# Differential attention: the slots are blanked in later pieces, the key moves go first

**Trace summary.** One profiled execution on the slowest core, in us unless ns is written; L12 is line 12 of the kernel. 1 busy time (PEld: TensorE's weight loads), 2 busy tenths in 40 slices (PEclk: granted clock), 3 DMA queues, 4 the chain that ended last, 5 costly groups with the idle time before them and its releaser, 6 DMA issues. The chain is left out here.

```text
span 3478.5 us, 112858 instructions
## 1 busy us (share of the span) xinstructions
PE 2856.8 (82%) x44720; PEld 1938.6 (56%) x44720; DVE 2346.2 (67%) x9943; ACT 1517.9 (44%) x4211; POOL 660.2 (19%) x394
## 2 busy tenths in 40 slices
PE   6695772677878756689984898999999999999898
PEld 2322442122222213679952444789888889888566
DVE  6524554677777716666638445788888888888787
ACT  3595541356565622678823333433333333333233
POOL 0000000378887930432200000000000000000110
PEclk8797886799999976889987999655555555555899
DMA  2000003111111024111121100000000000000000
GB/s 74 0 1 13 1 1 109 23 23 22 22 24 21 18 95 156 44 47 51 48 87 49 40 1 1 4 5 5 5 5 5 5 5 5 5 5 5 6 9 11
DMA packets 73620, 91.40 MB, mean 26 GB/s; under 512 B 20054, under 2 KB 63787, under 8 KB 72204
## 3 DMA queue, kind: packets, MB, share of 16 engines
q1 hardware_dynamic: 67712, 73.15, 7.1%
q0 software_dynamic: 3408, 9.34, 0.8%
q10 hardware_dynamic: 1988, 1.77, 0.2%
HBM read 54.96 MB, written 16.67 MB: 21 GB/s over the span
## 5 line engine op out<-in xcount | busy, mean ns | idle before, releaser
L3022 PE MATMUL gru_sums<-gru_keep,gru_u 128*128 128x4 f16 x12288 | 471.1, 166 | 3.4 <-issue 1.3
L3022 PEld LDWEIGHTS gru_sums<-gru_keep,gru_u 128*128 128x128 f16 x12288 | 410.7, 104 | 30.1 <-issue 3.8
L1418 DVE TENSOR_REDUCE diff_mx<-diff_m_ps 128x1 f32<-128x512 f32 x512 | 328.8, 683 | 100.6 <-PE diff_m_ps L1261 97.8
L3022 PE MATMUL gru_sums<-gru_hh_parts,gru_u 128*128 128x4 f16 x8192 | 362.4, 166 | 4.1 <-issue 3.3
L1369 ACT ACTIVATE diff_probs<-diff_s_ps 128x512 f32<-128x512 f32 x512 | 278.0, 595 | 154.5 <-PE diff_s_ps L1252 153.3
L3022 PEld LDWEIGHTS gru_sums<-gru_hh_parts,gru_u 128*128 128x128 f16 x8192 | 297.6, 104 | 4.5 <-issue 3.4
L1473 POOL TENSOR_TENSOR diff_sums<-diff_sums,diff_probs 128x2048 f32<-128x2048 f32 x64 | 289.3, 4520 | 18.3 <-ACT diff_probs L1369 14.6
L3060 ACT ACTIVATE gru_r_factors<-gru_sums 128x8 f32<-128x8 f32 x512 | 92.7, 181 | 420.2 <-PE gru_sums L3022 420.2
L3137 POOL COPY stream_b<-gru_h 128x512 f32 x8 | 8.8, 1097 | 1317.4 <-DVE gru_r_parts L3124 1317.4
L3022 PE MATMUL gru_sums<-gru_take_rests,gru_u 128*128 128x4 f16 x4096 | 254.1, 166 | 0.3 <-DVE gru_take_rests L3079 0.3
L3022 PE MATMUL gru_sums<-gru_r_parts,gru_u 128*128 128x4 f16 x4096 | 190.9, 169 | 31.6 <-DVE gru_r_parts L3100 4.4
(11 more groups left out here) (557 smaller groups left out, 6558.3 us busy)
## 6 DMA issues: line engine op xcount, KB each, us to landing
moe_weights<-in_L_ffn_W SPq DMA_DIRECT2D x16, 1024.0 KB, 12.8
diff_k_twice<-diff_high SPq DMA_DIRECT2D x128, 48.0 KB, 2.2
expert_slots<-diff_blank SPq DMA_DIRECT2D x1, 5031.0 KB, 19.5
stream_a<-expert_slots SPq DMA_DIRECT2D x39, 129.0 KB, 2.1
diff_q_twice<-diff_high SPq DMA_DIRECT2D x256, 16.0 KB, 1.8
moe_weights<-in_L_cond_w_R SPq DMA_DIRECT2D x1, 4096.0 KB, 14.0
moe_both<-expert_pairs SPq DMA_DIRECT2D x4, 1024.0 KB, 9.3
stream_b<-in_x SPq DMA_DIRECT2D x4, 512.0 KB, 8.5
```

The costliest lines, as they stand in the source:

```text
L1418: dve.tensor_reduce(mx[:, i % 2, kt, at:at + 1], m_ps[:, m % 3, :], X_AXIS, ALU.max).then_inc(ph.maxes_ready, 1)
L3022: last = pe.matmul(sums[:, par, g, m * B:(m + 1) * B], part[:, g, c, m * P:(m + 1) * P], state[:, c * B:(c + 1) * B], start=False, stop=(l ...
```

**Starting point.**

| what | us |
|---|---|
| median of 3 runs | 3483.86 (3481.92 to 3491.45) |
| the profiled execution | 3480.36, span 3478.5 |
| prologue of the block, in the trace | 558.8 to 577.4 |
| stream: first and last matmul of the maxima | 617.3 to 1204.9 |
| stream: last matmul of the scores | 1238.6 |
| first indirect write into the slots | 1405.2 |

**Computes.**

```
def _L0_attn_ref(x, q1_w, q2_w, k1_w, k2_w, v_w, c_w, subln_w, lq1, lk1, lq2, lk2, bn_gamma, bn_beta):
    ...
    mean = jnp.mean(x, axis=(0, 1))
    var = jnp.var(x, axis=(0, 1))
    xn = (x - mean) * jax.lax.rsqrt(var + BN_EPS) * bn_gamma + bn_beta
    q1 = _heads(xn @ q1_w.T, B, T, HEAD)
    ...
    att1 = jax.nn.softmax(jnp.einsum('bhtd,bhsd->bhts', q1, k1) * scale, axis=-1)
    att2 = jax.nn.softmax(jnp.einsum('bhtd,bhsd->bhts', q2, k2) * scale, axis=-1)
    lam = jnp.exp(jnp.sum(lq1 * lk1)) - jnp.exp(jnp.sum(lq2 * lk2)) + LAMBDA_INIT
    att = att1 - lam * att2
    y = jnp.einsum('bhts,bhse->bhte', att, v)
    y = y * jax.lax.rsqrt(jnp.mean(y * y, axis=-1, keepdims=True) + RMS_EPS) * subln_w
    ...
    return y @ c_w.T
```

**Patch.** The blanking leaves the head of SyncE's queue: the zeros are written in six pieces, issued ahead of the moves of items 8 to 13, and the goal column ahead of those of item 16, with no wait behind it until the end of the queue. In the prologue the bound over the weights is found ahead of lambda, and ScalarE normalises the first sequence as soon as the affine factors stand, so its tile `xn` is allocated one function further out.

```diff
 AHEAD = 3
 MOVES = 16
+BLANK_FROM, BLANK_PIECES = 8, 6
 
 
 def differential_block(nc, K, io, slots, xcT, x1T):
...
@@ -1104,8 +1106,12 @@
                 dve.wait_ge(ph.affine_loaded, 32)
                 step(dve.tensor_tensor(affine[:, 0, :], affine[:, 1, :], bnw[:, 0, :], ALU.mult))
                 step(dve.tensor_tensor(affine[:, 1, :], affine[:, 0, :], mv[:, :, 0], ALU.mult))
-                step(dve.tensor_tensor(affine[:, 1, :], bnw[:, 1, :], affine[:, 1, :], ALU.subtract))
-
+                dve.tensor_tensor(affine[:, 1, :], bnw[:, 1, :], affine[:, 1, :], ALU.subtract).then_inc(ph.affine_ready, 1)
+
+                dve.tensor_reduce(bounds[:, 1:3], bnw[:, :, :], X_AXIS, ALU.max, apply_absolute_value=True)
+                dve.wait_ge(ph.weights_loaded, 16)
+                dve.tensor_reduce(bounds[:, 0:1], wqk[:, :, :].rearrange("p c n -> p (c n)"), X_AXIS, ALU.max, apply_absolute_value=True
+                                  ).then_inc(ph.bounds_found, 1)
                 dve.wait_ge(ph.small_loaded, 16 * (4 + P // VD))
                 step(dve.tensor_tensor(lam[:, 0::2, :], lam[:, 0::2, :], lam[:, 1::2, :], ALU.mult))
                 ask(dve.tensor_reduce(lamc[:, 0:2], lam[:, 0::2, :], X_AXIS, ALU.add))
@@ -1118,11 +1124,6 @@
                     dve.tensor_copy(rows_of[32 * j:32 * j + 32, 0:2], rows_of[0:32, 0:2])
                 dve.tensor_copy(weigh[0:64, :], ones[0:64, 0:1])
                 dve.tensor_copy(weigh[64:P, :], lamc[64:P, 0:1])
-
-                dve.tensor_reduce(bounds[:, 1:3], bnw[:, :, :], X_AXIS, ALU.max, apply_absolute_value=True)
-                dve.wait_ge(ph.weights_loaded, 16)
-                dve.tensor_reduce(bounds[:, 0:1], wqk[:, :, :].rearrange("p c n -> p (c n)"), X_AXIS, ALU.max, apply_absolute_value=True
-                                  ).then_inc(ph.bounds_found, 1)
                 dve.wait_ge(ph.bounds_turned, 1)
                 step(dve.tensor_reduce(corner[:, 0:1], small_ps[0:3, 0:P], X_AXIS, ALU.max))
                 dve.tensor_scalar(corner[:, 1:4], ident[0:3, 0:3], corner[:, 0:1], None, ALU.mult).then_inc(ph.bounds_reduced, 1)
@@ -1144,20 +1145,29 @@
             def _(act):
                 answer = Answers(act, ph.asked, ph.answered)
                 answer(affine[:, 0, :], affine[:, 1, :], ACT.Sqrt)
+                act.wait_ge(ph.affine_ready, 1)
+                normalize(act, ph, xn, xcT, affine, 0)
                 answer(lamc[:, 2:4], lamc[:, 0:2], ACT.Exp)
         nc.all_engine_barrier()
 
-        diff_stream(nc, ph, ident, ones, rows_of, unit, eps, affine, weigh, wqk, wv, wc, sub, mx, mx_parts, blank, nowhere, slots, xcT, x1T)
+        diff_stream(nc, ph, ident, ones, rows_of, unit, eps, affine, weigh, wqk, wv, wc, sub, mx, mx_parts, blank, nowhere, xn, slots, xcT, x1T)
         ph.rejoin()
 
 
-def diff_stream(nc, ph, ident, ones, rows_of, unit, eps, affine, weigh, wqk, wv, wc, sub, mx, mx_parts, blank, nowhere, slots, xcT, x1T):
+def normalize(act, ph, xn, xcT, affine, b):
+
+    for c in range(DC):
+        last = act.activation(xn[:, b % 2, c, :], xcT[:, c, b * T:(b + 1) * T], ACT.Identity,
+                              bias=affine[:, 1, c:c + 1], scale=affine[:, 0, c:c + 1])
+    last.then_inc(ph.xn_ready, 1)
+
+
+def diff_stream(nc, ph, ident, ones, rows_of, unit, eps, affine, weigh, wqk, wv, wc, sub, mx, mx_parts, blank, nowhere, xn, slots, xcT, x1T):
 
 
 
     with ExitStack() as inner:
         sb = lambda name, shape: inner.enter_context(nc.sbuf_tensor(f"diff_{name}", shape, F32))
-        xn = sb("xn", [P, 2, DC, T])
         half = lambda name, *shape: inner.enter_context(nc.sbuf_tensor(f"diff_{name}", [P, AHEAD + 1, *shape], F16))
         high, low, q_twice, k_twice = half("high", T), half("low", T), half("q_twice", T), half("k_twice", 3, T)
         v = sb("v", [P, 2, TT, H, VD])
@@ -1198,15 +1208,17 @@
         with nc.Block() as block:
             @block.sync
             def _(sp):
-                sp.dma_start(slots.rearrange("(j p) r -> p j r", p=P), blank[:, :].unsqueeze(1).to_broadcast([P, SLOT_TILES, ROW])
-                             ).then_inc(ph.blanked, 16)
-                sp.wait_ge(ph.blanked, 16)
-                sp.dma_start(slots.rearrange("(j p) r -> p j r", p=P)[:, :, GOAL_AT:ROW], nowhere[:, :].unsqueeze(2),
-                             allow_slow_non_contiguous=True
-                             ).then_inc(ph.blanked, 16)
-                sp.wait_ge(ph.blanked, 32)
+                by_tile = slots.rearrange("(j p) r -> p j r", p=P)
                 sp.wait_ge(ph.rows_set, 3)
                 for i in range(ITEMS):
+                    j = i - BLANK_FROM
+                    if 0 <= j < BLANK_PIECES:
+                        lo, hi = SLOT_TILES * j // BLANK_PIECES, SLOT_TILES * (j + 1) // BLANK_PIECES
+                        sp.dma_start(by_tile[:, lo:hi, :], blank[:, :].unsqueeze(1).to_broadcast([P, hi - lo, ROW])).then_inc(ph.blanked, 16)
+                    if j == BLANK_PIECES + 2:
+                        sp.wait_ge(ph.blanked, 16 * BLANK_PIECES)
+                        sp.dma_start(by_tile[:, :, GOAL_AT:ROW], nowhere[:, :].unsqueeze(2), allow_slow_non_contiguous=True
+                                     ).then_inc(ph.blanked, 16)
                     k = i % (AHEAD + 1)
                     sp.wait_ge(ph.high_ready, i + 1)
                     for j in range(4):
@@ -1219,6 +1231,7 @@
                     for j in range(4):
                         k_at = slice(32 * j + HD, 32 * j + 2 * HD)
                         sp.dma_start(k_twice[k_at, k, 0, :], low[k_at, k, :]).then_inc(ph.keys_moved[k], 16)
+                sp.wait_ge(ph.blanked, 16 * (BLANK_PIECES + 1))
                 for k in range(AHEAD + 1):
                     sp.wait_ge(ph.keys_moved[k], MOVES * 16 * (ITEMS // (AHEAD + 1)))
@@ -1346,13 +1359,6 @@
 
             @block.scalar
             def _(act):
-                def normalize(b):
-                    for c in range(DC):
-                        last = act.activation(xn[:, b % 2, c, :], xcT[:, c, b * T:(b + 1) * T], ACT.Identity,
-                                              bias=affine[:, 1, c:c + 1], scale=affine[:, 0, c:c + 1])
-                    last.then_inc(ph.xn_ready, 1)
-
-                normalize(0)
                 grain = act.alloc_register("diff_grain")
                 act.reg_load(grain, unit[:, :].bitcast(I32)[0:1, 2:3])
                 for i in range(-AHEAD, ITEMS + 7):
@@ -1377,7 +1383,7 @@
                                 act.wait_ge(ph.o_turned, i - 2)
                             act.activation(oT[:, (i - 1) % 2, :], o_ps[:, :], ACT.Identity, scale=weigh[:, 0:1]).then_inc(ph.o_taken, 1)
                         if s == 3 and i >= 0 and rel == 1 and i // PAIRS + 1 < B:
-                            normalize(i // PAIRS + 1)
+                            normalize(act, ph, xn, xcT, affine, i // PAIRS + 1)
                         if s == 3 and done_batch is not None and rel == 1:
                             act.wait_ge(ph.squares_ready, PAIRS * (done_batch + 1))
                             act.activation(ms[:, done_batch % 2, 1, :, :], ms[:, done_batch % 2, 0, :, :], ACT.Sqrt, scale=1.0 / VD,
```

More of the change, by code:

```diff
@@ L1027, in differential_block @@
          ph.combined, ph.squared, ph.squares_ready, ph.rooted, ph.factors_ready, ph.y_ready, ph.y_turned, ph.y_taken, ph.mixed, ph.mixed_taken,
-         ph.rows_set, ph.high_ready, ph.max_split, ph.bounds_found, ph.bounds_turned, ph.bounds_reduced, ph.bounds_spread,
+         ph.rows_set, ph.affine_ready, ph.high_ready, ph.max_split, ph.bounds_found, ph.bounds_turned, ph.bounds_reduced, ph.bounds_spread,
          *ph.keys_moved) = ph.semaphores(
@@ L1035, in differential_block @@
             "combined", "squared", "squares_ready", "rooted", "factors_ready", "y_ready", "y_turned", "y_taken", "mixed", "mixed_taken",
-            "rows_set", "high_ready", "max_split", "bounds_found", "bounds_turned", "bounds_reduced", "bounds_spread",
+            "rows_set", "affine_ready", "high_ready", "max_split", "bounds_found", "bounds_turned", "bounds_reduced", "bounds_spread",
             *(f"keys_moved_{k}" for k in range(AHEAD + 1)))
@@ L1057, in differential_block @@
         nowhere = ph.sb("nowhere", [P, SLOT_TILES])
+        xn = ph.sb("xn", [P, 2, DC, T])
         with ExitStack() as brief, nc.Block() as block:
```

**After the run.** Change in run time: -0.83%.

| | us |
|---|---|
| before, 6 runs | 3482.89 (3473.35 to 3491.45) |
| changed, 6 runs | 3456.12 (3452.45 to 3461.15) |
| ratio | 0.9917 (95% interval 0.9901 to 0.9933) |

The kernel is faster by 26.8 us of medians. The profiled execution of the changed kernel took 3461.15 us, its span is 3459.4.

The account below looks back on a forecast made before the run. The prediction took the bound to be the chain headed by item 0's key moves, held behind the blanking in SyncE's queue. 21.9 + 3.3 = about 25 us off 3483.9 gives 3459; it predicted 3458 us, range 3450 to 3466.

Parts of the forecast that it names:

- The hole of 21.9 us: Stage start: item 0's ready high halves wait behind the blanking in SyncE's queue; issuing their moves at once saves 21.9 us.
- The prologue: Before the stream: earlier normalising and the bound over the weights beside lambda save 1.3 + 2 us.
- The six pieces of zeros: Among moves of items 8 to 16: each 3.2 us piece should fit SyncE's 7.7 us wait per item.
- the strongest objection: Pieces delay moves without slack: 6 x 3.2 + 7.7 = 26.9 us come back, time about 3486; slower given 0.01.
- The goal column: Among the moves: its 7.7 us just fills one SyncE wait and may delay one item by a microsecond or two.
- A few microseconds more through a higher clock of TensorE: From the moves to steady state: TensorE's shorter rest could save a few microseconds more if it keeps a higher clock.

**Why the prediction was right, and what it missed.**

The main cause. SyncE's queue began the stream with the blanking of the slots (zeros, a wait, the goal column, a wait), and the moves that the first maxima need came behind it. In the kernel before, the high halves stood 21.9 us before their first move was issued; in the changed kernel 0.09 us. With the blanking's place changed alone, the prologue as before, the first maxima matmul came 21.3 us sooner after the prologue's start (37.2 us against 58.5), and the kernel ran at 0.9947 of the time before (0.9927 to 0.9966). Everything behind inherits this start: from the last scores to the end the traces of the kernel before and of the changed one both have 2240 us.

- The hole of 21.9 us, forecast to vanish: it did, 21.8 of it.
- The prologue, forecast at 3.3 us (2 from the bound over the weights found ahead of lambda, 1.3 from normalising ahead of the barrier): 3.9 in the two traces, as the high halves are ready 21.0 us after its start in place of 24.9. Of this, 2.8 us are the earlier end of the prologue (15.6 us after its start in place of 18.4), and 1.0 lie behind it. The bound over the weights ran at once (the weights had landed), and VectorE's wait for the small loads fell from 3.31 to 1.06 us. These parts do not simply add: with the new prologue alone and the blanking still first, the high halves were ready early too and waited 21.1 us, so the earlier normalising gave nothing. That run still reached its first maxima 5.0 us sooner, 3.1 from the earlier end of the prologue and 1.8 from a shorter blanking.
- The six pieces of zeros, forecast at 3.2 us each and hidden in SyncE's wait for the next high halves: hidden they were, but mis-sized. They landed after 4.7 and 5.6 us (medians of the two sizes), each 0.4 to 3.9 us before the next moves were issued. The six items around them took 108.3 us, against 108.0 in the kernel before and 108.2 with the blanking behind the last moves. So the strongest objection, that 26.9 us would be paid back, fails.
- The goal column, forecast to delay one item by one or two microseconds: this step failed. It landed 9.6 us after its issue, 1.7 us into the next moves, but SyncE issued those moves in 10.25 us as in the kernel before, the first of them landed after 2.4 us in place of 2.2, and the item took 19.9 us in both. The prediction took running past SyncE's wait for a delay; the transfers ran side by side. There was room besides: the last of these moves was issued by 890.36 and they are read at 895.82.
- A few microseconds more through a higher clock of TensorE after the shorter rest: this step failed too. The first maxima ran at a granted clock of 0.50 in both kernels: TensorE came back at the low level, 1.2 GHz, after 6.2 us of rest as after 28.1. In the step that follows (second projection to third) the clock averaged 0.61 against 0.58, and the step took 22.2 us against 22.1.
- Not forecast: from the first maxima to the last projection the changed trace is 1.4 us longer, 558.9 against 557.5, and the cause stays open. It is not the blanking, for with all of it behind the last moves the stretch is 558.4 us. Single steps differ both ways: the fourth (fourth projection to fifth) took 19.8 us against 18.4 at nearly the same mean clock, 0.85 against 0.86, and the seventh 22.2 us at 0.85 against 23.6 at 0.78, and 21.5 at 0.92 with the queue changed alone. Over four edits and both kernels the stretch lies between 554.7 and 561.4 us. What sets the dips of the clock was not tried.
- Whole times scatter by more than these steps. With the queue changed alone the last scores start 23.2 us sooner than in the kernel before, yet the stages behind them took 2246.9 us against 2239.7 to 2240.3 in the five other traces, and the median fell by 16.4 us (11.8 to 25.4). So the 7.9 us between that median, 3464.0, and the changed kernel's are not all the prologue's, to which the traces give 4.4.

The sum of the traces, 3.9 + 21.8 - 1.4 = 24.3 us up to the last projection, agrees with the forecast 25; the medians say 26.8, with an interval of 0.67 to 0.99% (23.3 to 34.5 us) that holds it. The difference of the two profiled spans, 19.1 us, is smaller because the changed execution came to the block 4.9 us later.

**What to carry to other kernels.**

A queue's first entries should be those that something waits for; bulk stores that are read only stages later belong where the queue's own engine idles, and that is read from its waits (here 7.7 us per item). Dropping the wait is not enough: the bulk must not stand ahead of the urgent transfers either, which in one run cost 10.3 us with no wait behind it. Two gains on one path do not simply add: one that ends in front of a longer wait is worth nothing until that wait is gone.

**What was not expected of the hardware.**

Issuing a DMA can itself be held. In one run with 5031 KB of zeros issued just ahead of the moves of item 0 and no wait between, SyncE's next issue took 9.48 us in place of 0.74, and the first matmul that needed the moves came 10.3 us later than with the zeros elsewhere; that is how the cost of a queue shows when no wait is in the program. The Trainium skill, DMA: Bandwidth & Descriptors, Queues, rings and completion order, says that each DMA engine consumes the descriptors of a ring in the order of the ring; by that rule the descriptors of the small moves are not taken up ahead of those of the zeros. The trace agrees with it: the zeros, issued at 579.76, landed 18.1 us later, at 597.9, and the first move, issued at 582.07, landed at 597.9 as well, 15.8 us after its issue, in place of 2.3 in the changed kernel.

The row of the zeros in that run shows 0.37 us, for a landing after 18.1. The Trainium skill, Perfetto Trace Analysis, Per-instruction lifecycle, warns of this: the data movement of a DMA falls outside the window that its row reports. The trace agrees; the time to landing, or the wait for it, is the row to read.

The landing time of the same zeros, 5031 KB in one DMA, also scatters: 19.5 us in the kernel before, 18.1 with the new prologue alone, 19.2 behind the last moves.
